# Router of a batch moved into the attention of the next one, and ten expert slots of the third group moved behind the last batch

### What is the reference?

```python
h = _layernorm(x) * (1 + ca) + sa
x = x + ga * attention(h)                  # rope, causal softmax, w_proj
h = _layernorm(x) * (1 + cb) + sb
scores = sigmoid(h @ router_weight.T)      # [tokens, 16]
# groups of 4 experts; two best groups by the sum of their two best biased scores; then the top 4 experts
w = picked / picked.sum(-1) * 2.5
out = sum over e of combine[:, e] * (silu(h @ w_gate[e].T) * (h @ w_up[e].T)) @ w_down[e].T
x = x + gb * out
```

### What was edited?

The router steps of batch b leave its tail for pairs 0 to 2 of the attention of batch b + 1; its rank matmul and placing go to pair 3, and its scatter to heads 8 to 13. With that the table of a group is finished in pairs 5 and 6 and its first slots begin in the middle of the first batch's tail (they began in pair 4 before). The last ten slots of the third group are kept out of batches 12 to 15 and run behind the last tail, around the last batch's router and scatter. Seven batches instead of eight are combined inside attentions, nine at the end, and `yg`, the target of the gathers, gets four buffers instead of two, with the semaphores to match. The diff is cut to its core.

```diff
+ROUTER_PARTS = (((0, 1, 2), (3, 4), (5, 6, 7, 8), (9, 10, 11, 12, 13)),
+                ((14,), (15,), (16, 17), (18,)),
+                ((19,), (20,), (21, 22), (23, 24)))
...
-TAIL_PLACES = (4, 1)
-MORE_PLACES = (7, 3)
-BEGIN_PAIR = 4
-END_PAIR = 3
-SECOND_IN_PAIR = (7, 6)
+TAIL_PLACES = (4, 7)
+MORE_PLACES = (1, 3, 5, 6)
+BEGIN_PLACE = 4
+END_PAIR = 6
+RANK_PAIR = 3
+YG_BUFS = 4
+KEPT = 10
+SCATTERS = {8: (0, 1, 2), 9: (3, 4, 5), 10: (6, 7, 8), 11: (9, 10, 11), 12: (12, 13), 13: (14, 15)}
...
-        pairs = [(b, p) for b in range(first, end) for p in range(PAIRS) if b > first or p > BEGIN_PAIR]
+        pairs = [(b, p) for b in range(first + 1, end) for p in range(PAIRS)]
         if not last:
             pairs += [(end, p) for p in range(END_PAIR + 1)]
         wanted = [(b, p, 0) for b, p in pairs]
-        wanted += [(b, PAIRS, u) for u in TAIL_PLACES for b in range(first, end)]
-        wanted += [(b, PAIRS, u) for u in MORE_PLACES for b in range(first, end)]
-        wanted += [(b, p, 1) for p in SECOND_IN_PAIR for b in range(first, end)]
+        for u in TAIL_PLACES + MORE_PLACES:
+            wanted += [(b, PAIRS, u) for b in range(first, end) if b > first or u >= BEGIN_PLACE]
         q = FIRST_DUO[k - 1]
-        for b, p, u in sorted(wanted[:DUOS[k - 1]]):
+        for b, p, u in sorted(wanted[:DUOS[k - 1] - (KEPT if last else 0)]):
             if p == PAIRS:
                 tail_slot[b, u] = q
             else:
                 pair_slots.setdefault((b, p), []).append(q)
             q += 1
-        assert q == FIRST_DUO[k]
+        assert q == FIRST_DUO[k] - (KEPT if last else 0)
     pending = list(range(BATCH))
     for b in range(PART_FIRST[2], BATCH):
-        if PART_OF[pending[0]] <= PART_OF[b] - 2:
+        behind = PART_OF[b] - PART_OF[pending[0]]
+        if behind >= 3 or behind == 2 and b > PART_FIRST[PART_OF[b]]:
             combines[b] = pending.pop(0)
...
-                    if first and p == 1:
-                        fill_pads(k - 1)
-                    if first and p == BEGIN_PAIR:
-                        if k >= 2:
-                            store_rows(FIRST_DUO[k - 1] - 1)
-                        part_begin(k - 1)
-                    if b in COMBINE and p in (4, 5):
-                        load_residual(COMBINE[b], p - 4)
+                    if b in COMBINE and p == 6:
+                        load_residual(COMBINE[b], 0)
+                        load_residual(COMBINE[b], 1)
                     for q in PAIR_SLOTS.get((b, p), []):
                         slot(q)
-                    if b in COMBINE and p >= 6:
-                        store_out(COMBINE[b], p - 6)
-                        load_residual(COMBINE[b], p - 4)
+                    if first and p == 5:
+                        fill_pads(k - 1)
+                    if first and k >= 2 and p == END_PAIR:
+                        store_rows(FIRST_DUO[k - 1] - 1)
                 for u in range(TAIL_SLOTS):
+                    if first and u == BEGIN_PLACE:
+                        part_begin(k - 1)
                     if (b, u) in TAIL_SLOT:
                         slot(TAIL_SLOT[b, u])
-                    if b in COMBINE and u in (2, 4):
-                        store_out(COMBINE[b], 1 + u // 2)
-                if b == LAST:
-                    store_rows(FIRST_DUO[k] - 1)
+                    if b in COMBINE and u in (0, 1):
+                        store_out(COMBINE[b], u)
+                        load_residual(COMBINE[b], 2 + u)
+                    if b in COMBINE and u in (4, 6):
+                        store_out(COMBINE[b], u // 2)
...
             store_x1(LAST)
+            for q in range(FIRST_DUO[-1] - KEPT, FIRST_DUO[-1]):
+                slot(q)
+            store_rows(FIRST_DUO[-1] - 1)
             fill_pads(len(PARTS) - 1)
             part_begin(len(PARTS) - 1)
...
-                        if b:
-                            pe.wait_ge(placed.sem, placed.at(b - 1, 1))
-                        if b and PART_OF[b] != PART_OF[b - 1]:
-                            pe.wait_ge(table_ready.sem, PART_OF[b])
+                    if g == 1 and b:
+                        pe.wait_ge(placed.sem, placed.at(b - 1, 1))
+                    if g == 2 and b and PART_OF[b] != PART_OF[b - 1]:
+                        pe.wait_ge(table_ready.sem, PART_OF[b])
...
+                    if p == RANK_PAIR and b:
+                        pe.wait_ge(ot_ready.sem, ot_ready.at(b, 1))
+                        rank(b - 1)
...
-                rank(b)
-                if more:
                     fill_s(n, 1, 0)
                     max_rows(n, 0)
                     for k in range(1, S_FILLS - 1):
                         fill_s(n, 1, k)
-                if b == LAST:
-                    part_end(len(PARTS) - 2)
...
+            for i in range(KEPT):
+                if i == 2:
+                    rank(LAST)
+                slot_a(FIRST_DUO[-1] - KEPT + i)
+                slot_b(FIRST_DUO[-1] - KEPT + i)
+            part_end(len(PARTS) - 2)
+            pe.wait_ge(placed.sem, placed.at(LAST, 1))
             table_rows(len(PARTS) - 1)
             part_begin(len(PARTS) - 1)
...
+                    first = b and PART_OF[b] != PART_OF[b - 1]
+
+                    def router_part(i):
+                        if b and p < len(ROUTER_PARTS):
+                            route(b - 1, *ROUTER_PARTS[p][i])
+
+                    if first and p == 6:
                         table_out(PART_OF[b - 1])
-                    if p == 3 and b and PART_OF[b] != PART_OF[b - 1]:
-                        rows_table(PART_OF[b - 1])
                     if ahead:
                         row_max(b, p + 2, 0)
                     if p + 1 < PAIRS:
                         maxima_in(b, p + 1)
+                    router_part(0)
                     if ahead:
                         row_max(b, p + 2, 1)
                         row_max(b, p + 2, 2)
                     if slots:
                         gate(slots[0])
+                    router_part(1)
                     if ahead:
                         row_max(b, p + 2, 3)
                     if slots:
                         up(slots[0])
+                    router_part(2)
                     if ahead:
                         row_max(b, p + 2, 4)
                         row_max(b, p + 2, 5)
                         maxima(b, p + 2)
-                    if len(slots) == 2:
-                        gate(slots[1])
-                        up(slots[1])
-                    if b in COMBINE and p >= 5:
-                        weigh(COMBINE[b], p - 5)
+                    router_part(3)
+                    if p == RANK_PAIR and b:
+                        place_tokens(b - 1)
+                        if first:
+                            tile_table(PART_OF[b - 1])
                     if b < LAST:
                         if p == 4:
                             norm1(b + 1, True)
-                        if p == 5:
+                        if p == 6:
                             norm1(b + 1, False)
                             ve.wait_ge(h1_ready.sem, h1_ready.at(b, KC))
                             nc.vector.tensor_copy(modA[:], mods[:, b + 1, :]).then_inc(mod_a.sem, 1)
+                    if first and p == 6:
+                        rows_table(PART_OF[b - 1])
+                    if b in COMBINE and p >= 6:
+                        weigh(COMBINE[b], 2 * p - 12)
+                        weigh(COMBINE[b], 2 * p - 11)
...
-                route(b, 0, 1, 2)
                 units(10)
-                route(b, 3, 4, 5, 6, 7, 8, 9, 10)
                 units(11)
-                route(b, 11, 12, 13)
                 units(12)
-                route(b, 14, 15)
                 if more:
                     row_max(n, 0, 0)
-                route(b, 16)
                 units(13)
-                route(b, 17, 18)
                 if more:
                     row_max(n, 0, 1)
-                units(14)
-                route(b, 19, 20, 21)
-                if more:
                     row_max(n, 0, 2)
                     row_max(n, 0, 3)
-                units(15)
-                route(b, 22, 23, 24)
+                units(14)
                 if more:
                     for k in range(4, S_FILLS - 1):
                         row_max(n, 0, k)
                     maxima(n, 0)
-                place_tokens(b)
+                units(15)
                 if more:
                     row_max(n, 1, 0)
                     maxima_in(n, 0)
                     for k in range(1, S_FILLS - 1):
                         row_max(n, 1, k)
                     maxima(n, 1)
-                k = PART_OF[b]
-                if b == PART_FIRST[k] + PARTS[k] - 1:
-                    tile_table(k)
...
+            def kept(*numbers):
+                for i in numbers:
+                    gate(FIRST_DUO[-1] - KEPT + i)
+                    up(FIRST_DUO[-1] - KEPT + i)
+
```

(65 more changed lines are left out.)

### Where does the old version spend its time?

How to read it: one execution, slowest core, us unless ns; L and a number is a source line. 1 busy time by engine, 2 the same in 40 slices (tenths; PEclk the granted TensorE clock), 3 DMA queues, 4 the chain that set the end, 5 groups by cost and what they waited for, 6 DMA issues and landing times. The chain is left out here.

```text
span 2491.3 us, 37895 instructions
## 1 busy us (share of the span) xinstructions
PE 2095.4 (84%) x11408; PEld 1314.0 (53%) x11408; DVE 1443.7 (58%) x3602; ACT 996.8 (40%) x2036; POOL 887.1 (36%) x1242
## 2 busy tenths in 40 slices
PE   6988888888899999988898999988998989648840
PEld 4454545454656555555555565554656565436520
DVE  3555556566564646466666656576666666524445
ACT  2333343423445444434344454444454544314420
POOL 1114141414141313225253443535262534343346
PEclk8676767677989898978999898989899999869975
DMA  5010101112131213124233223334232424256655
GB/s 188 1 39 30 39 31 38 38 33 79 42 113 50 95 43 98 56 68 129 77 117 98 93 72 113 91 98 123 79 115 73 130 64 130 72 161 196 189 154 142
DMA packets 172241, 223.89 MB, mean 90 GB/s; under 512 B 21872, under 2 KB 151552, under 8 KB 170512
## 3 DMA queue, kind: packets, MB, share of 16 engines
q1 hardware_dynamic: 147472, 154.33, 19.8%
q0 software_dynamic: 24576, 67.14, 8.7%
HBM read 129.03 MB, written 100.75 MB: 92 GB/s over the span
## 5 line engine op out<-in xcount | busy, mean ns | idle before, releaser
L974 ACT ACTIVATE probs<-ps_t 128x512 f32<-128x512 f32 (+1 forms) x768 | 399.2, 526 | 657.7 <-PE ps_t L577 650.1
L583 PE MATMUL ps_s<-KT,QT 64*128 64x256 f32 (+2 forms) x1024 | 450.1, 483 | 39.9 <-DVE mmax L1219 17.1
L577 PE MATMUL ps_t<-QT,KT 64*128 64x256 f32 (+2 forms) x1024 | 404.3, 444 | 58.6 <-DVE mmax L1219 45.6
L1219 DVE TENSOR_REDUCE mmax<-ps_s 128x1 f32<-128x512 f32 (+1 forms) x512 | 316.4, 620 | 223.3 <-PE ps_s L587 209.4
L1775 POOL DMA_INDIRECT sorted_x<-h_tok,place_u x256 | 253.8, 991 | 362.3 <-DVE place_u L1522 297.8
L635 PE MATMUL ps_m<-w_exp,hT 128*128 x1280 | 354.0, 410 | 12.4 <-issue 10.2
L1752 POOL TENSOR_SCALAR_AFFINE_SELECT probs<-probs 128x384 f32<-128x384 f32 x256 | 135.3, 529 | 546.9 <-ACT probs L974 546.2
L1791 POOL DMA_INDIRECT yg<-sorted_y,row_y x256 | 250.8, 980 | 200.8 <-DVE xc L1281 105.9
L577 PEld LDWEIGHTS ps_t<-QT,KT 64*128 64x128 f32 x1024 | 190.5, 210 | 247.6 <-issue 196.3
L635 PEld LDWEIGHTS ps_m<-w_exp,hT 128*128 128x128 f32 x1280 | 231.2, 200 | 67.5 <-issue 43.9
L583 PEld LDWEIGHTS ps_s<-KT,QT 64*128 64x128 f32 x1024 | 209.3, 227 | 81.7 <-DVE mmax L1219 35.6
(11 more groups left out here) (175 smaller groups left out, 2981.5 us busy)
## 6 DMA issues: line engine op xcount, KB each, us to landing
xs<-sorted_x SPq DMA_DIRECT2D x320, 128.0 KB
sorted_y<-ye SPq DMA_DIRECT2D x160, 256.0 KB
x_in<-x SPq DMA_DIRECT2D x16, 512.0 KB, 4.4
x<-x SPq DMA_DIRECT2D x16, 512.0 KB, 3.9
x_dram<-x SPq DMA_DIRECT2D x16, 512.0 KB, 5.3
sorted_x<-zeros SPq DMA_DIRECT2D x64, 128.0 KB
xc<-x_dram SPq DMA_DIRECT2D x64, 128.0 KB
y<-xc SPq DMA_DIRECT2D x64, 128.0 KB, 2.6
```

What stands on the lines that cost most here:

```text
L577: t_last = mm(t_bank[:, at:at + SEQ - q0], KT[t_rows, t_pair, kt * P:(kt + 1) * P], QT[t_rows, t_pair, q0:SEQ], start=True, stop=True)
L583: mm(s_bank[:, at:at + n], QT[s_rows, p, qt * P:(qt + 1) * P], KT[s_rows, p, 0:n], start=True, stop=False, skip_group_check=True)
L974: nc.scalar.activation(probs[:, h % PROB_BUFS, at:at + n], ps_t[:, f % 2, 0:n], ACT.Exp, scale=SCALE)\
L1219: ins = nc.vector.tensor_reduce(mmax[:, h, qt:qt + 1], ps_s[:, f % 2, 0:(qt + 1) * P], AX_X, ALU.max)
```

### How long did it take before?

| | before |
|---|---|
| median of 3 runs | 2490.45 us (2488.4 to 2493.85) |
| the profiled execution | 2493.37 us, span 2491.3 us |
| TensorE (PE) busy | 2095.4 us, 84% |
| VectorE (DVE) busy | 1443.7 us, 58% |
| ScalarE (ACT) busy | 996.8 us, 40% |
| GpSimd (POOL) busy | 887.1 us, 36% |
| mean granted TensorE clock | 0.852 of full speed |

### What was predicted before the run?

The prediction took TensorE to bound attentions and VectorE the stretch behind the router logits. It summed 2490 - 45 - 25 + 28 + 2 = 2450 us, leaned to 2446 for the clock, range 2405 to 2487.

### Faster or slower?

Slower: a run takes 0.85% more time than it did.

The change made the kernel slower: 2512.93 us (median of 4 runs, 2502.04 to 2518.02) against 2489.46 us, a ratio of 1.0085 with a 95% interval of 1.0049 to 1.0121. That is slower beyond its interval, but by less than the 2% at which a kernel counts as slower here, so of the forecast's three outcomes it is "same". The forecast was 2446 us and faster. The execution that was profiled took 2502.04 us, the fastest of the four, so its trace shows 9 us of the 21 us; the rest must lie in how long single batches take, which differs from run to run.

What follows compares the result with a forecast made beforehand.

Steps and rivals of the forecast that it cites:

- the forecast's three outcomes: Whole kernel: chances given to the change ending faster 0.85, same 0.05, slower 0.10.
- 45 us of gain: Router steps moved from the tail to the next attention: about 3 us saved in each of 15 batches, -45 us.
- TensorE sets the pace inside an attention, VectorE behind the logits: TensorE busy 19.94 of 20 us inside an attention; behind the router logits VectorE busy 16.02 of 18 us, TensorE 14.64.
- What the move can save is TensorE's idle time behind the logits, 3.4 us a batch: Behind the router logits: the router's move can save at most TensorE's idle time, 18 - 14.64 = 3.4 us a batch.
- 1 us off for fills that now wait: In the attention: fills that wait for a router step take 1 us a batch off the move's saving.
- The ten kept slots return 25 us: Batches 12 to 15: ten slots kept out save 2.5 us each, between 1 and 4.16 us, -25 us.
- The gap grows by 28 us: Last logits to last group: 43.5 us becomes about 72, as ten slots precede the fills in one DMA queue, +28 us.
- The rest nearly cancels, +2 us: Four gather buffers and one more batch to combine at the end nearly cancel, +2 us.
- 4 us off for the clock: Whole kernel: the sum of 2450 us leaned a little lower for the clock, to 2446.
- The prediction's way to end slower: Router steps between score fills cancel the move's gain; kept slots return 1 us each against +28: about 2510 us, slower 0.10.

### Why the change was slower and the prediction wrong

The main cause is the router's move, from which the prediction had expected 45 us of gain. This term of its sum is the step that failed. With the router of batches 0 to 14 put back into the tail and all else left as changed, the kernel took 0.9959 of the time before (0.9937 to 0.9981), and with the move 1.0085 (1.0049 to 1.0121): the move costs 31 us, with some 10 us of error either way. In the traces it is idle time of TensorE: over 15 batches the move saves 17.6 us of it in the tail and adds 48.2 us in the first four pairs of the attentions.

**"TensorE sets the pace inside an attention, VectorE behind the logits": right, and misused.** The prediction held that VectorE has room in the attention, and in pairs 0 and 1 it was indeed busy only 13.6 of 20.7 us. Room in the sum isn't room at the moment: between two score fills stands a row maximum of VectorE, and its two PSUM banks are the only slack. A router step ahead of that maximum can delay the next fill, and TensorE, busy for all but 0.05 of 39.6 us in pairs 0 to 3 of batch 13 with the router in the tail, idled 3.7 of 43.9 us there with the move. The Trainium skill, PSUM — Partial Sum Buffer, section "Engine vs sequencer instructions", says that VectorE's queue is strictly first in, first out. The trace is in keeping with it: in pair 3 of batch 13 VectorE ran five steps of the placing, 1.3 us, ahead of the row maximum, and the fill waited 1.30 us for it.

**"What the move can save is TensorE's idle time behind the logits, 3.4 us a batch": this failed.** The stretch does have that much idle time, but the move saved only a third of it: TensorE's idle time there was 51.3 us in 15 batches with the router in the tail and 33.7 with the router in the attention, 1.2 us less in each. The way from the logits to the first exponential fell from 21.9 to 18.7 us in batches without slots, but that counts the rank matmuls, which only changed their place, and with slots from 21.9 to 20.3.

**"1 us off for fills that now wait": this failed most.** The added idle time in pairs 0 to 3 is 48.2 us, 3.2 us a batch. In the batches with slots pairs 0 and 1 grew by 2.9 us and pairs 2 and 3 by 2.8 us, 5.7 us in all. Two parts can be told apart. With all but three of the router's steps emptied, pairs 0 and 1 gave back 2.0 of their 2.9 us, and pairs 2 and 3 only 0.2 of 2.8. So the second half isn't the long list of steps: it is pair 3, where the rank matmuls take 1.2 us of a TensorE with no spare time, and the placing stands on VectorE ahead of the next row maximum (1.3 us). These two were only moved together, so what each takes by itself is read from one trace and not tried.

**"The ten kept slots return 25 us": somewhat too much.** Without kept slots and with all else as changed, the last logits came at 2175.3 and 2174.6 us in two kernels. With ten slots kept out of the batches they came at 2152.0, 2153.9 and 2162.7 us in three: 12 to 23 us sooner, 19 in the mean.

**"The gap grows by 28 us": right in size and cause.** It grew by 30.6 us. Ten slots at 4.2 us stand ahead of the fills, which take 20.2 us in the same queue. With the fills issued between the kept slots the gap was 10 us shorter and the kernel took 10.5 us less. Set against a kernel that keeps no slots and makes the table of rows late (1.0039), the kept slots cost about 11 us, where the prediction had 3; the intervals of these kernels overlap.

**"The rest nearly cancels, +2 us", and 4 us off for the clock: wrong, and hidden by the first error.** The kernel with the router in the tail still has the kept slots, which cost about 11 us, and yet is 10 us faster than before. So the other parts (seven combines instead of eight inside the attentions, four gather buffers, other places for slots, scatters and weighing) gain some 20 us together. The traces show where: not in TensorE's idle time, which in batches 5 to 7 and 9 to 11 is 10.3 us a batch before and 10.2 with the router in the tail, but in its busy time for the same matmuls, 125.5 and 122.9 us a batch, at a mean granted clock of 0.908 and 0.933. Every kernel that has these parts reads 0.933 to 0.943 there, and 0.856 to 0.868 over a whole execution, where the kernel before has 0.846 to 0.855. Which of the parts raises the clock was not tried; one of them puts a slot behind the logits in the tails of batches 4 to 13, where the kernel before has one in batches 4, 8 and 12 to 15.

The sum as measured: +31 us for the router's move, +11 for the kept slots, -21 for the rest, 21 us in all. The last term was not measured by itself; it is what the first two leave over, and they come from kernels with the other part in place. The prediction's way to end slower (the move gives nothing, and the kept slots don't pay for the gap, 2510 us) named the right mechanism and came within 3 us of the time by luck: it gave the move too little harm and the rest no gain.

What stays open is why the batches without slots didn't lose. They took 122.6 to 123.0 us with the router in the attention, emptied, or in the tail, but for one of 126.3 us with the router in the tail. There the move saves 1.4 us of TensorE's idle time in the tail and adds 2.4 in pairs 0 to 3. That the clock hides the rest is a guess.

### What carries over to other kernels?

Work that is moved into a stage because its engine "has room" there must be held against the handshake of that stage: where engine A waits for engine B once in every microsecond or two and only two buffers lie between them, a step put ahead of B's answer can be paid by A, whatever B's busy share. It depends on the place: the router's steps that were emptied here were 72.3 us of VectorE's time and cost 25.1 us of TensorE's in all, about a third, while the 1.3 us of the placing were paid in full where we looked. Ask for the bounding engine's idle time in the new place before and after, and not for the mean of the other; a stretch in which it is busy 18.00 of 18.00 us gets longer with whatever is added to it. A group of slots that fills a gap shouldn't stand ahead of the issues that the next stage waits for in the same queue: with those issues put between the slots, 10 of the 31 us of the longer gap came back.

### What did the runs show of the hardware?

TensorE's clock stayed at its lower level (1.2 GHz; 0.50 to 0.52 by the windows) for some 40 us behind the logits of every batch without slots that we looked at, although it was then busy nearly all the time. In the 42.6 us ahead of the logits of batch 2 it had been busy 34.9 us, at 0.92. Windows behind these logits, at the start of batch 3, before and after:

```profile
414.60:454.60 40.00, 37.13 (x134) 19.56 (x138) 28.19 (x77) 9.33 (x18) 13.90 (x21) 0.50 0.09 33
454.60:464.60 10.00, 8.79 (x70) 4.23 (x62) 6.51 (x12) 5.12 (x10) 6.16 (x10) 0.96 0.15 52
```

```profile
415.30:455.30 40.00, 37.40 (x135) 18.06 (x135) 26.88 (x75) 9.32 (x18) 3.90 (x10) 0.50 0.00 1
455.30:465.30 10.00, 8.39 (x68) 4.91 (x66) 6.82 (x16) 5.09 (x10) 1.64 (x5) 0.96 0.01 2
```

The clock came back as late with the router moved as without. The Trainium skill, TensorE: Matmul & The Clock Gate, Part 1, says that activity releases the throttle; here 37 us in 40 that the profile counts as busy passed at the lower level, and the measurement decides.

With slots the clock behind the logits varies between batches that hold the same work, and it is worth 9 us. The batches that end at 1471.6 and at 1612.3 us in the changed kernel hold the same ten slots and took 131.4 and 140.7 us; their first 50 us ran at 0.93 and 0.73. TensorE's busy time in the two batches was 118.1 and 127.9 us, its idle time nearly the same (13.3 and 12.8):

```profile
1340.20:1390.20 50.00, 45.00 (x259) 27.68 (x259) 34.71 (x96) 19.99 (x43) 15.32 (x24) 0.93 0.40 123
...
1471.60:1521.60 50.00, 45.72 (x196) 28.59 (x200) 29.23 (x83) 16.23 (x34) 11.14 (x18) 0.73 0.37 110
```

This is more than the whole difference between the two profiled executions, so a single batch proves nothing by its length. Means over six batches are steadier: five kernels that are alike in them read 135.0 to 135.9 us.
